# Scatters moved behind a later attention tile, and bf16 products in TensorE's waits

**Trace summary.** The page is one execution under the profiler, slowest core; times in us unless marked ns, Lnnn a source line. Parts: engine busy times, 40 slices in busy tenths (PEclk is TensorE's granted clock), DMA queues, the critical chain, the costliest instruction groups (busy, mean ns, idle before and its releaser), DMA issues.

```text
span 348.8 us, 10938 instructions
## 1 busy us (share of the span) xinstructions
PE 259.6 (74%) x4578; PEld 203.6 (58%) x4578; DVE 203.2 (58%) x782; ACT 122.9 (35%) x274; POOL 96.7 (28%) x106
## 2 busy tenths in 40 slices
PE   4858788879979979969966457520689999999900
PEld 3556556757537757537855346410488888888800
DVE  5277798776556586638495425470665434344584
ACT  3357546642443643435432002230123333322300
POOL 0020014000274000354000620035035445554581
PEclk9985769685585685676685555555599999999965
DMA  6994000000010000010000100001312443521365
GB/s 212 344 393 201 5 0 7 4 4 2 9 48 11 4 4 3 16 49 4 4 5 2 36 29 5 2 15 47 113 54 87 120 124 92 165 83 39 134 226 160
DMA packets 18051, 24.95 MB, mean 72 GB/s; under 512 B 2663, under 2 KB 11256, under 8 KB 18002
## 3 DMA queue, kind: packets, MB, share of 16 engines
q1 hardware_dynamic: 15634, 20.02, 17.5%
q0 software_dynamic: 2368, 4.24, 3.8%
HBM read 12.62 MB, written 12.15 MB: 71 GB/s over the span
## 4 chain that ended last, share of the span: by engine, by line
PE 52%; DVE 13%; issue 13%; DMA 3%; ACT 2%; POOL 2%; SPq 0%; DVEq 0%; POOLq 0%
PE ps L1459 8%; PE ps L1552 8%; PE ps L1802 7%; PE ps L1785 7%; PE ps L1594 6%; PE ps L1489 3%; PE ps L1559 2%; PE ps L1579 2%; PE ps L1649 2%; DVE last_p L1386 2%; DVE arena L1021 2%; PE ps L1599 1%; POOL dispatched L617 1%; DMA arena<-pair_out 1%; PE ps L1627 1%
## 5 line engine op out<-in xcount | busy, mean ns | idle before, releaser
L617 POOL DMA_INDIRECT dispatched<-row,idx x32 | 33.1, 1033 | 129.9 <-DVE row L1163 88.9
L664 POOL DMA_INDIRECT pair_out<-arena,meta x40 | 39.6, 991 | 51.0 <-DVE arena L1377 36.8
L933 ACT ACTIVATE arena<-ps 128x385 f32<-128x385 f32 (+1 forms) x64 | 27.6, 439 | 68.5 <-PE ps L1785 57.8
L1552 PE MATMUL ps<-v,wts 32*32 32x9 f32 x2048 | 32.0, 190 | 17.3 <-issue 16.3
L1802 PE MATMUL ps<-w2t,arena 128*128 128x128 f32 x320 | 42.6, 281 | 2.4 <-DVE arena L1377 2.2
L1802 PEld LDWEIGHTS ps<-w2t,arena 128*128 128x128 f32 x320 | 39.9, 191 | 4.8 <-DVE arena L1377 3.6
L1552 PEld LDWEIGHTS ps<-v,wts 32*32 32x32 f32 x2048 | 29.3, 136 | 22.4 <-issue 22.2
L1785 PE MATMUL ps<-arena,w1t 128*128 128x256 f32 (+1 forms) x128 | 39.1, 447 | 1.1 <-issue 1.1
L1459 PE MATMUL ps<-const,arena 128*128 128x128 f32 x120 | 24.1, 349 | 16.3 <-DMA arena<-dispatched 12.4
L1785 PEld LDWEIGHTS ps<-arena,w1t 128*128 128x128 f32 x128 | 23.7, 197 | 11.3 <-issue 2.8
L1459 PEld LDWEIGHTS ps<-const,arena 128*128 128x128 f32 x120 | 19.0, 184 | 18.4 <-DMA arena<-dispatched 12.5
(11 more groups left out here) (188 smaller groups left out, 450.1 us busy)
## 6 DMA issues: line engine op xcount, KB each, us to landing
dispatched<-fill SPq DMA_DIRECT2D x12, 260.0 KB, 4.8
pair_out<-zero SPq DMA_DIRECT2D x6, 512.0 KB, 6.9
arena<-dispatched SPq DMA_DIRECT2D x8, 325.0 KB
w1t<-in_w SPq DMA_DIRECT2D x8, 256.0 KB
w2t<-in_w SPq DMA_DIRECT2D x8, 256.0 KB
arena<-pair_out SPq DMA_DIRECT2D x4, 512.0 KB
arena<-pair_out SPq DMA_DIRECT2D x4, 256.0 KB, 3.1
out<-arena SPq DMA_DIRECT2D x4, 256.0 KB, 3.0
```

Source lines behind the costliest of these rows:

```text
L617: pool.indirect_dma_start(disp_d, bass.IndirectOffsetOnAxis(ap=idx[:, p.g, t, k:k + 1], axis=0), row[:, p.g, t, k, :], None, bounds_check= ...
L664: pool.indirect_dma_start(pair_d, bass.IndirectOffsetOnAxis(ap=meta[:, u, a, 0:1].bitcast(U32), axis=0), orow[:, u, a, :], None, bounds_ch ...
L933: a_.activation(hid[:, u, f, c0:c0 + cn], ps[:, k % 4, 0:cn], ACT.Silu).then_inc(hid_done[u].sem, 1)
L1552: mm(O_ps[r, h * E1:(h + 1) * E1], wts[r, t % 2, h, :], v1[r, g % 2, t, h, :], start=(h == 0), stop=False, skip_group_check=True, tile_pos ...
```

**Timings so far.**

| | before |
|---|---|
| median of 3 runs | 352.57 us (351.59 to 354.25) |
| profiled execution, its own time | 350.65 us |
| its span | 348.8 us |
| busy: PE, DVE, ACT, POOL | 259.6, 203.2, 122.9, 96.7 us |
| mean granted clock of TensorE | 0.738 of full |

**Task.**

```python
def reference(x, Wq, Wk, Wv, Wbeta, bbeta, Wo, bo, ln_gamma, ln_beta, router_w, w1, w2, c, wmod):
    # x: 2 x 1024 x 128; 16 heads of 8; 8 experts of 128 -> 512 -> 128, top 2
    sa, ca, ga, sb, cb, gb = modulation(silu(c) @ wmod)
    h = layernorm(x) * (1 + ca) + sa
    # attention: per head and position, with q, k rotated and passed through elu + 1
    #   M = M * b_t + k_t v_t ; Z = Z * b_t + k_t      (two decays b_t per head)
    #   y_t = (q_t . M) / (q_t . Z + eps)
    a = ln_gamma * norm(h + y @ Wo + bo) + ln_beta
    x = x + ga * a
    h = layernorm(x) * (1 + cb) + sb
    k_probs, k_idx = top_k(softmax(h @ router_w.T), 2)          # renormalised
    rank = place of each (token, choice) pair in its expert's queue
    buf[expert, rank] += h                                       # if rank < capacity
    out_buf = silu(buf @ w1) @ w2                                # per expert
    pair_out = out_buf[expert, rank]                             # 0 where not kept
    return x + gb * (sum over the two of pair_out * k_probs + h)
```

**Change tried.** GpSimd: in iteration g of its loop, `dispatch(g - 1)` comes behind the keys of group g + 1 and waits for attention tile 0 of group g + 1; `dispatch(2)` and the two halves of group 3 wait for the last attention tile. TensorE: a new function multiplies two bf16 constants into a bank that is free, n products of 128 x 128 by 512 columns, whose result nobody reads; it is called at 14 places, with 4, 3, 2, 2 products in a body, 3 more in body 2, 29 in the last body ahead of its end, 34 at its end, and 21 before body 0. Two kinds of waits are added ahead of it, for banks to be free.

```diff
@@ -642,16 +642,16 @@
 
             pool.wait_ge(s_const, 16)
             keys_decayed(0)
+            residual_bias(0)
             for g in range(GROUPS - 1):
-                if g:
-                    dispatch(whole(g - 1), 0, TG)
-                else:
-                    residual_bias(0)
-
                 pool.wait_ge(u_ps.sem, u_ps.now(g))
                 keys_decayed(g + 1)
                 residual_bias(g + 1)
-
+                if g:
+                    pool.wait_ge(att_ps.sem, att_ps.now(g + 1, 1))
+                    dispatch(whole(g - 1), 0, TG)
+
+            pool.wait_ge(att_ps.sem, att_ps.now(GROUPS - 1))
             dispatch(whole(GROUPS - 2), 0, TG)
             dispatch(half_a, half_a.lo, half_a.hi)
             dispatch(half_b, half_b.lo, half_b.hi)
@@ -1458,6 +1458,11 @@
             def tr(out, in_, **kw):
                 return nc.tensor.transpose(out, in_, ident[0:in_.shape[0], 0:in_.shape[0]])
 
+            def keep_streaming(bank, n):
+
+                for _ in range(n):
+                    mm(bank.rearrange("p (n c) -> p n c", c=P), ident_b[:], later_b[:].unsqueeze(1).to_broadcast([P, 4, P]), start=True, stop=True)
+
             def norm_T(g):
 
                 for t in range(TG):
@@ -1686,28 +1691,39 @@
                     decayed_query_T(n)
                     out_project(whole(g))
                     scores(n, 0)
+                    keep_streaming(T6, 4)
                     adds(n, 0)
 
                     pe.wait_ge(qiT_done.sem, qiT_done.now(n))
+                    keep_streaming(T6, 3)
                     scores(n, 1)
                     adds(n, 1)
                     attention(n, 0)
+                    keep_streaming(T4, 2)
                     second_T(whole(g))
                     if m < GROUPS:
                         norm_T(m)
+                    pe.wait_ge(w_done.sem, w_done.now(n, 2))
+                    keep_streaming(ps[:, 0, :], 2)
                     route(whole(g))
                     if m < GROUPS:
                         logit_bias(m)
                         decay_logits(m)
                         project(m, 0, 1)
+                    else:
+                        keep_streaming(ps[:, 0, :], 3)
                     ranks(whole(g))
                 else:
 
                     pe.wait_ge(row_done.sem, row_done.before(g))
                     input_back(half_a)
                     output_T(half_a)
+                    pe.wait_ge(y_done.sem, y_done.now(g, 2))
+                    keep_streaming(T6, 5)
                     out_project(half_a)
                     attention(g, 2)
+                    pe.wait_ge(w_done.sem, w_done.now(g))
+                    keep_streaming(ps[:, 0, :], 4)
                     attention(g, 3)
                     second_T(half_a)
                     input_back(half_b)
@@ -1715,9 +1731,13 @@
                     route(half_a)
                     out_project(half_b)
                     ranks(half_a)
+                    keep_streaming(ps[:, 0, :], 12)
                     second_T(half_b)
+                    keep_streaming(ps[:, 0, :], 3)
                     route(half_b)
+                    keep_streaming(ps[:, 0, :], 5)
                     ranks(half_b)
+                    keep_streaming(ps[:, 0, :], 34)
 
             norm_T(0)
             pe.wait_ge(s_biasrow, 1)
@@ -1735,9 +1755,11 @@
                     f = mm(ps[:, 2, (2 * b + n) * DM:(2 * b + n + 1) * DM], c_rep[:, b, :], wmod[:, j * DM:(j + 1) * DM], start=True, stop=True)
             f.then_inc(s_modb, 1)
             pe.wait_ge(s_small, 32)
+            keep_streaming(ps[:, 3, :], 8)
             query_T(0)
             key_T(0, (T6, T7))
             pe.wait_ge(s_gate, 2)
+            keep_streaming(ps[:, 3, :], 5)
             pe.wait_ge(qx_done.sem, qx_done.now(0))
             pe.wait_ge(fqx_done.sem, fqx_done.now(0))
             pe.wait_ge(kT_done.sem, kT_done.now(0))
@@ -1748,6 +1770,7 @@
             scores(0, 1)
             adds(0, 1)
             attention(0, 0)
+            keep_streaming(T4, 8)
             norm_T(1)
             logit_bias(1)
             decay_logits(1)
```

**Effect.** The edit saved 4.7% of the run time.

| | before | with the change |
|---|---|---|
| median of 4 runs | 352.08 us (350.73 to 354.25) | 336.65 us (333.32 to 339.28) |
| profiled execution, its own time | 350.65 us | 339.28 us |
| its span | 348.8 us | 337.5 us |
| busy PE, DVE, ACT, POOL | 259.6, 203.2, 122.9, 96.7 us | 271.1, 203.6, 122.1, 96.5 us |
| mean granted clock | 0.738 | 0.820 |

The kernel became faster: the ratio is 0.9525, 95% interval 0.9422 to 0.9628.

A forecast was written before the change was run, and what follows sets the result against it. The prediction took the chain of waits to run mostly over TensorE, held in places by instruction delivery while GpSimd issues scatters. Its sum was 352.6 - 17 + 2 - 10 + 3 = 330.6, forecast as 330 us, 8 times in 10 between 314 and 343.

The forecast's parts named there:

- scatters that stall TensorE's small products: Scores and attention tiles beside three stretches of GpSimd's scatters: stalls worth about 6, 6 and 10.5 us.
- the scatters' gain: Up to the end of attention: scatters moved beside long products free TensorE's stalls, 17 us gained after VectorE's limit.
- 6 each were counted: Stalls of scores behind the first group's routing and in the next group, about 6 us each.
- an allowance for VectorE: Ahead of the end of attention: VectorE (DVE) limits part of what is freed, within the 17 us counted; no separate size.
- 3 us of loss: Last group's scores: the second group's scatters still meet small products from 191.1 us, so some 3 us come back.
- the end, forecast at +2 us: Behind attention: sixteen scatters take 20.5 us where the last ended 20.8 later before; 2 us added for a slowed last half.
- The credit for the clock: Long products on TensorE: bf16 products filling the waits ahead of them raise the clock, 10 us gained.
- the cost of the products: bf16 products on TensorE that outlast the wait they fill: 3 us charged.
- another side: Slower case: 10.2 us of scatters in the tail, some 8 of filling, against 10 gained, about 361 us; chance 0.06.
- a late delivery of TensorE's instructions: Scores and attention beside scatters: TensorE held not by data but by its instructions' delivery, about 6, 6 and 10.5 us.

**Why the prediction was right in sign and range, and which sizes were off.**

330 us was forecast, between 314 and 343; 336.65 was measured, from 352.08.

The main cause is the one that the prediction named, scatters that stall TensorE's small products. While GpSimd issues indirect scatters, TensorE gets through a stream of small products only in handfuls, waiting for nothing that the profile shows: before the change an attention tile beside eight scatters took 13 us, and another took 2.5. Moving the scatters behind a later attention tile, with no bf16 product added, took the kernel from 351.66 to 342.51 us. The bf16 products alone, with the scatters left in place, took it to 346.33. The two ratios, 0.974 and 0.978, multiply to 0.953, which is the whole change's 0.9525. About half of the gain, a little more, is thus the scatters', the rest the products'.

The step that was mis-sized is the scatters' gain, forecast at 17 us ahead of the end of attention. With the scatters moved alone, attention ended 12.6 us earlier. Body 1 (from its first state products to those of the next body) gave 4.5 us, from 51.2 to 46.7, and body 2 gave 3.9, where 6 each were counted ahead of an allowance for VectorE. The tile beside the scatters itself came free as counted, by 6.1 and 5.3 us. But the tile behind it took 1.4 and 1.1 us longer, in body 1 with two waits of 1.36 and 1.22 us, for nothing that the profile shows and beside no scatter. The wait for VectorE that the prediction allowed for shows in the whole change, where the next tile stands 1.18 us until VectorE has made the weights. The last body gave 5.6 where 7.5 were counted: the second group's scatters, issued until 188.3 us, met the scores of the last group, which took 5.3 us and not 1.5, where 3 us of loss had been allowed for, and the attention tile behind them stood 1.29 us more. Body 0 took 1.3 us longer, and no run shows why.

The second mis-sized term is the end, forecast at +2 us. With the whole change it grew by 6.8, from 25.0 to 31.8 us between the last attention tile and the experts' first transposes; with the scatters moved alone it grew by 3.6. Sixteen scatters in a row do take 20.5 us, as forecast, but they do not run in a row: the last half's routing runs beside the first twelve and is slowed by them. Its rows were ready 21.6 us behind the end of attention, where it had been 14.3 us before the change, and its own four scatters start 6.5 us behind the twelfth. With the third group's scatters taken out of the end, and all bf16 products left in, the rows were ready after 13.8 us. With the scatters left there and the 54 products behind attention removed, it was 19.1 us, and the stretch 28.9. So the scatters are most of the growth, and the rest, some 3 us, is those products, beside scatters only; the time without them was 334.66 us, no different from the whole change's 336.65.

The credit for the clock less the cost of the products, 7 us, was about right as a sum: the products alone brought 5.3 us by the medians, 7.7 by the ratio of 0.978. The two terms, 10 and 3 us, were not measured apart. The mechanism is uneven. In the profile of the change the long products of body 0 ran at a mean granted clock of 0.87 of 2.4 GHz instead of 0.59 and took 12.7 us instead of 15.6; in body 1 it was 0.68, and 16.0 us instead of 15.7. The Trainium skill says in "TensorE: Matmul & The Clock Gate", under "What's actually happening", that the slowed clock is the default and that activity lifts it; the trace agrees in body 0, at 0.87, and in body 1 much less, at 0.68. With the products alone it was the other body that gained: body 0 stayed at 0.62 and took 16.1 us, body 1 ran at 0.86 and took 12.6. And a higher clock is not all: with the third group's scatters not held back, body 1 ran at 0.81 beside the first group's scatters and still took 16.4 us, since its long products stood for 1.84 and 1.20 us, again for nothing that the profile shows.

The prediction feared another side, that the stall follows the scatters and the filling stands on the path. It came half true: the last group's scores lost about 4 us to it and the end 6.8. When the third group's scatters were not held back until the end of attention, one tile of scores took 16 us beside sixteen scatters; the end was 6.9 us shorter, and the time 339.8 us, not clearly different. Holding them back buys undisturbed attention with a longer end.

The prediction called the stall a late delivery of TensorE's instructions. The runs do not show that. With every row out of range the scatters moved no data, 0.00 MB where 0.53 had been, and the attention tile took 13.0 us as before; so it is not the traffic of the rows. That GpSimd is busy is not enough either: before the change its ordinary products of 2.9 us at 160.11 us ran beside a tile of scores that took 1.67. What in the issuing of a scatter holds TensorE, the making of its descriptors or the nearly empty packets, stays open.

**What to carry to other kernels.**

Lay indirect scatters beside long products and away from streams of small ones, and look at what the streams behind them will meet: a scatter moved can be a stall moved. Long products are less exposed here, not safe: beside eight scatters they stood for nothing in one profile and for 3.0 us in another, where a tile of small ones lost 6 to 10.5. At the end of a stage, work that the last scatters wait for should not run beside the other scatters of the same stage, which here made it ready some 5 us later. Filling products that raise the clock should stand in waits that lead to long products; the 54 behind the last attention tile brought no time here.

**What the runs showed of the hardware.**

A scatter of 128 rows takes mostly 0.97 us on GpSimd, every 1.28 us, with its rows written and without. The Trainium skill says in "Perfetto Trace Analysis", under "DMA Instruction — SWDGE (GPSIMD)", that the profiled span of such a DMA ends with the last descriptor made and not with the data moved; the run without rows agrees, with 0.97 us for 0.00 MB as for 0.53 MB in eight scatters.

Scatters also hold the other engines, though not everywhere. In the change ScalarE and VectorE, which waited for two different products of TensorE, both started at about 221.3 us, 1.9 us behind a row of twelve scatters, and the first product had been ready near 217.2. With the 54 bf16 products behind attention removed, VectorE stood 2.00 us between two instructions of its own chain, at 212.3 us, beside the ninth and tenth scatter of a row. But in the kernel before, its routing of the last half ran beside the first three scatters of a row with no wait over 0.37 us.

"Issue" of 1.0 to 1.5 us stands in attention tiles beside no scatter as well (1.46 us at 173.23 in the change). No run shows what makes it, but the traces hold a hint: it begins about 1 us behind a packet of the DMA queue named "instruction", at 172.0 us there, and so do the waits of 1.36 and 1.22 us that stood in body 1 with the scatters moved alone (packets at 104.2 and 108.0 us, waits from 105.28 and 109.22). This suggests, and does not show, that TensorE waits there for its instructions.
